# Low halves of the experts' gate and up weights: computed by GpSimd instead of VectorE

## The diff under test

`placed_low` takes the engine, its instruction builder and the semaphore to raise. Pieces 0 to 3 are now issued on GpSimd, right behind `attended(3)`, and raise the new semaphore `s_glo`; the four calls in VectorE's routing are gone. VectorE keeps pieces 4 to 7. TensorE waits for `s_glo` at 4 before the experts' first tile, and for `s_elo` at 4 before the first down projection.

```diff
-        def placed_low(dve, i):
+        def placed_low(eng, i, builder, done):
             high, low, _ = placed[i]
-            dve.wait_ge(s_phi, i + 1)
-            nc.vector.tensor_tensor(low, low.bitcast(F32), high.bitcast(F32), ALU.subtract).then_inc(s_elo, 1)
+            eng.wait_ge(s_phi, i + 1)
+            builder.tensor_tensor(low, low.bitcast(F32), high.bitcast(F32), ALU.subtract).then_inc(done, 1)
...
@@ gpsimd
             attended(3)
+            for i in range(4):
+                placed_low(pool, i, g, s_glo)
...
@@ vector, routing
             v.tensor_copy(ones_b[:], ones[:])
-            placed_low(dve, 0)
-            placed_low(dve, 1)
             dve.wait_ge(s_logit, NC)
...
             link(v.tensor_tensor(w2, second, inv, ALU.mult))
-            placed_low(dve, 2)
...
             v.tensor_copy(row_i[:], row_f[:, 1, :]).then_inc(s_row, 1)
-            placed_low(dve, 3)
             add_shared(0)
-            placed_low(dve, 4)
+            placed_low(dve, 4, v, s_elo)
...
@@ tensor
-            pe.wait_ge(s_elo, 4)
+            pe.wait_ge(s_glo, 4)
...
-                    pe.wait_ge(s_elo, len(placed))
+                    pe.wait_ge(s_elo, 4)
```

More of the change, by code:

```diff
@@ L258, in build_program @@
         s_phi, s_elo = sem("expert_weights_high"), sem("expert_weights_low")
+        s_glo = sem("gate_up_weights_low")
         s_wscaled = sem("w_out_scaled")
@@ L1814, in _ @@
             rows_low(0, 0)
-            placed_low(dve, 5)
+            placed_low(dve, 5, v, s_elo)
             rows_low(1, 1)
-            placed_low(dve, 6)
+            placed_low(dve, 6, v, s_elo)
             gated(0, 0)
-            placed_low(dve, 7)
+            placed_low(dve, 7, v, s_elo)
             for j in range(1, 4):
```

## The program it belongs to

```python
# layer 1: scores of a position against its own key, softmax over the scores, times the value
out = attn * v                       # then x1 = x + out
# layer 2, on xn = layernorm(x1)
logits = xn @ gate_weight.T
topk_w, topk_idx = jax.lax.top_k(softmax(logits), 2)
topk_w = topk_w / (sum(topk_w) + 1e-20)
g = silu(xn @ w_gate[e].T) * (xn @ w_up[e].T)   # for the experts that were picked
y = sum_e cw[e] * (g @ w_down[e].T) + shared_mlp(xn)
```

## Baseline

| What | Value |
|---|---|
| Time, median of 3 runs | 649.34 us (648.82 to 650.04) |
| The profiled execution's own time | 648.12 us |
| Its span in the profile | 646.3 us |
| Busy over the span | PE 551.0 us (85%), DVE 428.4 (66%), ACT 302.2 (47%), POOL 177.6 (27%) |
| The chain that ended last, by engine | PE 62%, DVE 25%, ACT 6% |
| Gate and up pieces' high halves, ACT (`guh`) | 4 x 1.37 us, from 40.1 to 45.5 us |
| Their low halves, DVE (`gul`) | 4 x 1.62 us: two from 78.91, one at 89.12, one at 107.54 |
| GpSimd's last sum of attention (L1280) | ends at 67.04 us; idle then until 78.93 |
| Sum of attention before that (L1280) | 56.28 to 58.62 us |
| Chain from the last router matmul to the routing | PE to 81.03, ACT logits copy 81.05, ACT L1411 81.66 to 83.27, DVE L1666 at 83.30 (0.54 us idle before it) |

### Its profile

One profiled execution on the slowest core, in us unless ns is written; L12 is line 12 of the kernel. 1 busy time (PEld: TensorE's weight loads), 2 busy tenths in 40 slices (PEclk: granted clock), 3 DMA queues, 4 the chain that ended last, 5 costly groups with the idle time before them and its releaser, 6 DMA issues.

```text
span 646.3 us, 9714 instructions
## 1 busy us (share of the span) xinstructions
PE 551.0 (85%) x3109; PEld 451.5 (70%) x3110; DVE 428.4 (66%) x911; ACT 302.2 (47%) x645; POOL 177.6 (27%) x171
## 2 busy tenths in 40 slices
PE   1941775799999999889889769999988989999997
PEld 1840455688878787668677536777767757989897
DVE  5989988644343356497985939888886885455331
ACT  2572341354444442468777844554546535152320
POOL 0157212433232053151400158667610000000000
PEclk9985786999798999789899969999989999999999
DMA  8200700233232251120100000000050000000101
GB/s 298 107 23 32 189 1 17 82 110 96 76 109 73 66 181 41 33 65 10 58 0 2 1 10 3 3 2 2 2 197 1 1 0 1 18 16 2 33 1 65
DMA packets 24260, 32.73 MB, mean 51 GB/s; under 512 B 4912, under 2 KB 19728, under 8 KB 24224
## 3 DMA queue, kind: packets, MB, share of 16 engines
q1 hardware_dynamic: 15200, 17.84, 8.7%
q0 software_dynamic: 3408, 9.31, 5.1%
q10 hardware_dynamic: 5616, 5.11, 2.3%
HBM read 22.85 MB, written 9.40 MB: 50 GB/s over the span
## 4 chain that ended last, share of the span: by engine, by line
PE 62%; DVE 25%; ACT 6%; issue 5%; DMA 1%; SPq 1%; ACTq 0%; DVEq 0%
PE bank L399 16%; PE bank L401 14%; PE bank L400 14%; PE bank L550 4%; DVE cv L829 3%; DVE xhat L1538 2%; PE bank L1962 2%; PE bank L560 2%; PE bank L1848 2%; DVE xs L829 2%; DVE stats L1515 2%; PE bank L565 2%; PE bank L1977 1%; DVE X L806 1%; PE bank L541 1%
## 5 line engine op out<-in xcount | busy, mean ns | idle before, releaser
L1305 POOL DMA_INDIRECT gx<-normed_rows,row_i x39 | 38.8, 994 | 87.0 <-PE bank L1962 61.1
L1848 PE MATMUL bank<-K,xhat 128*128 128x128 f32 x128 | 25.1, 329 | 42.7 <-DVE xhat L1538 42.7
L1313 POOL DMA_INDIRECT xs<-slots_out,slot_i x32 | 35.8, 1119 | 70.9 <-DVE X L806 41.1
L399 PE MATMUL bank<-xTh,w1h 128*128 128x512 f32 x128 | 52.7, 412 | 0.8 <-DVE xTl L1560 0.8
L1848 PEld LDWEIGHTS bank<-K,xhat 128*128 128x128 f32 x128 | 17.5, 160 | 49.5 <-issue 40.1
L400 PE MATMUL bank<-xTl,w1h 128*128 128x512 f32 x128 | 50.1, 392 | 0.0
L401 PE MATMUL bank<-xTh,w1l 128*128 128x512 f32 x128 | 50.1, 391 | 0.0
L1120 DVE TENSOR_TENSOR stage<-stage,bank 128x512 f32<-128x512 f32 x32 | 22.0, 687 | 40.9 <-ACT stage L1077 40.7
L1077 ACT ACTIVATE stage<-bank 128x512 f32<-128x512 f32 x32 | 19.1, 598 | 63.0 <-PE bank L401 62.9
L829 DVE SCALAR_TENSOR_TENSOR cv<-xin,cw,cv 128x512 f32<-128x512 f32 x51 | 37.7, 744 | 8.6 <-ACT cv L613 8.4
L550 PEld LDWEIGHTS bank<-xdt,Mt 128*128 128x128 f32 x256 | 33.5, 205 | 7.3 <-issue 5.2
(11 more groups left out here) (307 smaller groups left out, 1797.4 us busy)
## 6 DMA issues: line engine op xcount, KB each, us to landing
slots_out<-yo ACTq DMA_DIRECT2D x39, 128.0 KB, 1.7
gul<-in_w_gu_t SPq DMA_DIRECT2D x4, 704.0 KB, 9.1
X<-in_x SPq DMA_DIRECT2D x4, 512.0 KB, 6.9
normed_rows<-xhat SPq DMA_DIRECT2D x4, 512.0 KB, 3.7
w_raw<-in_w_t SPq DMA_DIRECT2D x4, 512.0 KB, 5.7
out<-X SPq DMA_DIRECT2D x4, 512.0 KB, 2.9
stage<-in_w_in SPq DMA_DIRECT2D x2, 644.0 KB, 5.1
d1l<-in_w_down_t SPq DMA_DIRECT2D x2, 512.0 KB, 5.8
```

The costliest lines, as they stand in the source:

```text
L399: nc.tensor.matmul(o, ah, bh, start=first, stop=False)
L1305: g.indirect_dma_start(gx[j % 4][:], None, xn_dram, bass.IndirectOffsetOnAxis(row_i[:, j:j + 1], 0)).then_inc(s_gx[j % 4], 16)
L1313: g.indirect_dma_start(got[t % 4][:, k, :], None, ys_dram, bass.IndirectOffsetOnAxis(slot_i[:, k, t:t + 1], 0)).then_inc(s_got[t % 4], 16)
L1848: last = nc.tensor.transpose(norm_bank(n, k)[:, i * P:(i + 1) * P], xhat[:, c * TPC + i, k * P:(k + 1) * P], ident)
```

## On the chip

Change in run time: +1.5%.

| | Before | After |
|---|---|---|
| Time, median of 4 runs each | 649.69 us (648.82 to 651.62) | 659.50 us (658.30 to 660.42) |
| Ratio | | 1.0146, 95% interval 1.0117 to 1.0174 |
| Span of the profiled execution | 646.3 us | 656.3 us |
| Its granted TensorE clock, mean | 0.923 | 0.919 |
| GpSimd busy | 177.6 us | 186.8 us |

The kernel became 9.8 us slower, which by the interval is 7.6 to 11.3 us. The prediction was 656.3 us, range 652.0 to 659.5, so the measured median lies on the upper bound of the range.

The account below looks back on a forecast made before the run. VectorE was taken to bound the kernel from 64 to 105 us, through normalisations and routing. +9.0 us delay less 1.6 saved gave +7.4, about 656.7 us; predicted 656.3, range 652.0 to 659.5, chance of slower 0.88.

Parts of the forecast that it names:

- One of VectorE's four subtractions stands on the chain: In VectorE's routing: only one of the four gul operations moved to GpSimd lies on the chain, saving 1.6 us.
- One xhat for each GpSimd instruction: VectorE's second chunk: last three xhat each wait for one subtraction, the variance operation for the fourth; third chunk 9 us late.
- all waiting xhat pass in one gap: Alternative at the normalisations: waiting xhat pass together between GpSimd's instructions; delay about 5.4 us, sum +3.8 us, 653.1; no separate chance.
- Routing follows it: After the third chunk's normalisation: routing is late with it through TensorE and ScalarE; nothing added to the 9 us.
- TensorE then works almost without a gap: After the row list the experts wait for: TensorE has almost no gap, so a shift should reach the end.
- the predicted 7.4: Whole kernel: net slowdown in us, +9.0 for the late normalisation less 1.6 saved, giving about 656.7 us.
- the delay: At the third chunk's normalisation: start near 80.3 instead of 71.27 us, entered in the sum as +9.0 us.
- the likeliest case: VectorE beside GpSimd's subtractions: one xhat let through for each subtraction; the basis of the predicted 656.3 us.

## Afterwards

### Why the prediction was right about the hold and short in its size

The main cause of the measured 9.8 us is shown. VectorE's normalisation instructions (xhat) did not run beside GpSimd's subtractions; they were let through one for each GpSimd instruction, and the held xhat stand on the chain that sets the end. In the profile of the change the second chunk's four xhat took 11.90 us instead of 3.40, one of them alone 3.16 us beside a subtraction of 3.20. With the subtractions left out altogether they took 3.39 us again and the kernel 647.97 us, ratio 0.9940 to before (0.9904 to 0.9975). With each subtraction cut in four, GpSimd was busy longer (14.83 us) but the loss over before fell to about 3.2 us (ratio 1.0049, interval 1.0010 to 1.0088, all of it below the change's 1.0117 to 1.0174).

The size is less certain than the cause. The 9.8 us stand against 4 runs of the kernel before with a median of 649.69 us. Its 21 runs beside the experiments had a median of 651.84, and against these the change's 659.50 would be 7.7 us more, though the two were not run beside each other.

- **One of VectorE's four subtractions stands on the chain, 1.6 us are saved.** Right. With the subtractions left out, the routing from the exponential to the row list took 22.6 us against 24.1. The two that ran while the routing waited for logits, and the one behind the row list, gave nothing to the chain.
- **One xhat for each GpSimd instruction: the third chunk starts near 80.3, 9 us late.** Right for the hold: the third chunk started at 79.93, 8.7 us late. The three xhat of the second chunk waited for three subtractions; the fourth subtraction then ended at 79.78 beside statistics that it does not hold up, and the variance instruction behind them waited only 0.1 us or so. The alternative, that all waiting xhat pass in one gap, is refuted by TensorE's transposes behind single xhat at 70.47, 73.63 and 76.78.
- **Routing follows it (the third chunk) through TensorE and ScalarE, with no further term.** This is the step that fell short, and the path was partly another. The prediction took VectorE to bound this stretch. Before the change the chain stood on TensorE from 67.33 to 81.03 us, and after it, it went from the second chunk's last xhat over a transfer of down weights (5.93 us) and ScalarE's copy of them to the fourth chunk's square root; the third chunk's normalisation stands on neither. VectorE waited 1.80 us for that square root instead of 0.89, and the fourth chunk started 9.6 us late. A transfer as long also occurs without any subtraction on GpSimd: with them left out it took 6.44 us and the wait was 2.40. From the fourth chunk's xhat to the routing it then took 9.8 us instead of 8.35, as TensorE's clock fell from 1.00 (82 to 86 us) to 0.50 (88 to 90 us) amid the router's last matmuls. Why it fell there is not shown. With the subtractions left out, or put behind the normalisations, the same stretch took 8.3 us. Together the routing restarted 11.0 us late.
- **TensorE then works almost without a gap, so a shift should reach the end.** Only roughly. After the 1.62 us came off, the shift was 9.5 us at the row list; it shrank to 7.0 us by the first combined row. 1.0 us of that fell in the shared expert's down projection, whose matmuls went from 0.21 us each (lower level) to 0.12 (upper) 2.5 us after its start (118.4 against 115.9 us), and before the change only 4.8 us after it (111.2 against 106.4). At the start of the state-space scan the shift was 7.5 us. That this is close to the predicted 7.4 is luck: about 2 us too many at the routing had been lost again on the way, neither of which was forecast. The scan then added 2.7 us, with TensorE at 0.50 in its first 10 us against 0.83 in the profile of before. With no subtraction on GpSimd at all the scan took 99.4 us and had the same 0.50, so these 2.7 us belong to when the clock rose in the profiled execution of before (some 3 us into the scan, against 10), or to a cause downstream of the shift that no run isolated. One profiled execution of each kernel doesn't decide between the two, and that part stays open.

The predicted time, 656.3 us, is 3.2 us under the measured 659.5, which lies exactly on the upper bound of the range; two of the four runs were above it. So the range held by luck. The term that was mis-sized is the delay, taken as +9.0 us. It was 8.6 us by the end of the second chunk's xhat, which is the hold itself, 11.0 us at the routing's restart, and 10.0 + 1.6 = 11.6 us over the whole span.

The Trainium skill, SBUF — State Buffer, section "SBUF: two separate sides", states the exclusion: VectorE and GpSimd share one pair of ports, which is "an exclusive lock, not a bandwidth split", held for a whole instruction. This case's traces agree: 3.16 us for one xhat beside a subtraction of 3.20, and less loss, not more, when GpSimd's work was cut finer though longer.

The Trainium skill, SBUF — State Buffer, section "Who interferes with whom", says which VectorE instructions want the pair: those in a two-port mode, which `tensor_scalar` can enter, and those with two SBUF inputs while GpSimd's instruction reads SBUF, as the subtractions do; on this chip `tensor_reduce` never does. This case's traces agree: with the subtractions moved beside the routing, three tensor_tensor of two SBUF operands went from 0.29 to between 1.57 and 3.12 us, and the reductions stayed at 0.29. For xhat, which has one tensor operand, the case stays open: with GpSimd idle each took 0.35 us, as long as the statistics over the same 128x256, so its time shows no faster mode, and no run here shows why it wants the pair.

### What to carry to other kernels

Moving elementwise work from a busy VectorE to an idle GpSimd is not free parallelism. Before moving it, list the VectorE instructions that will run beside it, mark those with both operands in SBUF and the `tensor_scalar` on SBUF data (even one of 128x4 took 0.68 us beside GpSimd instead of 0.17), and charge each with one whole GpSimd instruction, in alternation, until GpSimd's work is used up. Put such work beside VectorE stretches that read PSUM or reduce, or off the critical path; where neither can be had, cut it into short instructions, which here cost 3.2 us (0.7 to 5.7) instead of 9.8 (7.6 to 11.3), each against the runs of the kernel before beside it; by the plain medians, of runs that were not made side by side, the cut kernel was 3.8 us faster than the uncut one. No placement on GpSimd that was measured here was as fast as leaving the work on VectorE.

A shift found early in a kernel is not a constant to its end: here it was 11.0, 7.0 and 10.0 us at three places of the same execution. Part of that is the granted clock, 1.0 us in the down projection; the rest is not taken apart.

### What the runs showed of the hardware

- What had been forecast as the likeliest case is now shown. The wait is for a turn, not for the end of the other engine's work: with GpSimd's instructions back to back, exactly one waiting VectorE instruction passed between two of them (transposes behind single xhat at 70.47, 73.63 and 76.78 us).
- Short instructions cost GpSimd itself something. Cut in four, a subtraction of 128x352 took 0.92 to 0.99 us and the sixteen took 14.83 us together, against 12.72 us for four of 128x1408. Little of it comes from the turns: the two that began at 70.25 and 71.14, beside VectorE's xTl and statistics, took 0.93 us each, and the three that began from 66.50 to 68.37, beside xhat, 0.97.
- The kernel before varied more than expected over many runs: 645.65 to 654.27 us over the 21 that stood beside the experiments, where the first 4 lay within 648.82 to 651.62 us.
